# A decoder kernel: another order of work in three head attentions, masks applied after the exponential in two of them, and split one-pass projections in the last

## The chip, the core and the metric

The kernel runs on one core of a Trainium2 chip. The metric is the device time of one execution in microseconds (us). The engines that matter are TensorE (PE; its weight loads are listed as PEld), VectorE (DVE), ScalarE (ACT) and GpSimd (POOL); SyncE (SP) issues transfers. Each engine works through its own list of instructions in order, and the lists wait for one another through semaphores.

## What is computed

The reference is a decoder of two layers on x of shape (32, 128, 256), each block with a layer norm ahead and a residual sum behind. In order: causal self-attention with 16 heads of 16 and rotary positions (the program calls this block l0a), single-head cross-attention (l0x), a top-1 mixture of eight experts (l0f), self-attention with a window of 64 keys (l1a), cross-attention with an RMS norm and rotary positions on query and key (l1x), and a feed-forward with fake quantisation (l1f). The change is in the three head attentions. Cut to that:

```python
dots = jnp.where(i[:, None] < i[None, :], -100000.0, jnp.einsum('bnih,bnjh->bnij', q, k))   # l0a
allowed = (j <= i) & (j > i - WINDOW); scores = scores + window_mask                          # l1a
q = rope(rms_norm(tgt @ Wq), tgt_pos); k, v = split(src @ Wkv); k = rope(rms_norm(k), src_pos)   # l1x
out = softmax(scores) @ v;  x = x + out @ Wo
```

## The kernel before

The six blocks follow one another; x stays in SBUF. A block takes the 32 sequences (128 tokens, one per partition, by 256) one after another in a software pipeline (`pipeline`, L49): every engine has a `body(t, ...)` that names its steps for several sequences, and "iteration t" works on sequence t at stage 0, t-1 at stage 1 and so on. The first five iterations and the last ones are written out, the middle is a loop of four iterations. Nothing but the order within `body` and the semaphores sets who runs when.

`heads_attention` (L128) serves l0a, l1a and l1x. Its stages before are 0 to 4, with SC = 3 (scores) and PV = 4 (weighted values). For one sequence:

- DVE takes mean and variance (`norm_statistics`, L114, L116), POOL adds eps and takes the power -1/2 (L122, L124), DVE normalises (xn, L468), PE turns xn (`turn_x`, L233) and ACT copies it out (L552). For l0a, whose weights are split into a high and a low part in a one-pass format (F32R), DVE also forms the low part of xn (xn_low, L493).
- PE projects query and key (`project_qk`; l0a L246, l1x L250 and L254, l1a L259) and value (`project_v`, L274). l0a does it in three terms, high by high, high by low, low by high. l1a and l1x use full float32.
- l0a and l1x rotate: DVE multiplies by the cosine (L447), POOL by the sine (L589), DVE adds (l0a L477; l1x L479, where the RMS factor comes from POOL's power of 32 columns, L605, and is multiplied in by L432). PE turns the result (`turn_qk`, L285) and ACT copies it to q_t and k_t (L516, L519).
- PE computes the scores of all 16 heads into four banks (`scores`, L296). For l0a and l1a it then adds the mask as one more bf16 product per bank (L303). DVE takes the negative maximum of each bank (L417) and splits it in two parts (L422, L424); PE turns them (`turn_max`, L325), ACT copies (L544).
- PE computes the scores again, keys on the partitions (`scores_turned`): for l0a and l1a it starts each bank with the mask turned (L311, four products of 128x512), then the scores (L318); `add_max` (L334) adds the negative maximum. ACT takes four exponentials (L509), one per bank, into probs_t.
- In the next iteration PE forms the weighted values and the row sums (`weighted_values`, L346) after the next sequence's scores. ACT copies (L531), PE turns (L355), DVE divides (L459, L462), PE turns (L362), ACT copies (L560), PE projects (`project_out`, L368), DVE adds to x (L501). For l0a POOL has added the output bias to x (L596).

The four score banks have no second copy: PE's next `scores` waits for all four exponentials. PE's order within an iteration is scores, weighted_values, project_qk, turn_o, (l1x: turn_qk), turn_max, scores_turned, add_max, turn_x, turn_o_n, project_v, project_out, (l0a: turn_qk). ACT's has xn_t between the first and the second exponential. In l1x the source for key and value comes by two transfers ahead (L212).

The expert weights are split on POOL behind l0a (`split_experts`, L1688, L1692), and l0a's own weights at the start (L1606, L1608).

## Time and profile before

| | |
|---|---|
| median of three runs | 1712.68 us (1711.1 to 1719.55) |
| the profiled execution | 1714.25 us, of which the span from the first to the last instruction is 1711.5 us |
| l0a, first to last L296 | 48.8 to 389.0 us |
| l1a, first to last L296 | 806.3 to 1139.8 us |
| l1x, first to last L296 | 1184.1 to 1501.2 us |
| mean granted PE clock | 0.947 of full speed |

In the rows further down, a timeline line gives the start in us from the start of the span, the length in us, the engine, the line of the kernel, the operation, what it writes and from what, how many instructions were merged, and in brackets how long the engine sat idle before it and who ended that. The lengths of PE lines are modelled and overlap their successors by some tenths, so on PE the distance between two starts is what a step takes.

### The profile page before, as it was taken

Reading aid. Unit: us, or ns where it says so; the run is one execution under the profiler, and the core shown is the slowest. Engines: PE = TensorE matmul, PEld = TensorE weight load, DVE = VectorE, ACT = ScalarE, POOL = GpSimd, SP = SyncE. Lnnn points to the kernel's source line nnn. Section 1 sums busy time; section 2 is a strip of 40 time slices with the busy share of each in tenths; the row PEclk is TensorE's granted clock in tenths of the full one; section 3 lists DMA queues with packets and bytes.
Section 4 is the critical chain, followed back from the end, with each engine's and each line's share of the span. In section 5 each row is a group of like instructions: output and inputs, shape, how many; then the busy total and the mean of one; then the engine's idle time right before and its main releaser. Section 6 shows DMA issues by size and latency. Waiting matters only on the chain. (4 is left out here: it accounts for less than half of the span.)

```text
span 1711.5 us, 45661 instructions
## 1 busy us (share of the span) xinstructions
PE 1464.5 (86%) x16654; PEld 1100.0 (64%) x16654; DVE 1127.2 (66%) x2829; ACT 674.2 (39%) x1590; POOL 534.1 (31%) x652
## 2 busy tenths in 40 slices
PE   2899999997998999997999999985999999822866
PEld 1677777765996777775777777754777777611323
DVE  4777777763776888885444444434776777757987
ACT  0344444432332111111444444432555555533844
POOL 2333323350111111110000000006888888714007
PEclk9999999998999999998999999997999999975987
DMA  7000000000110000000000000000000000010002
GB/s 261 2 2 0 0 0 0 0 2 16 34 31 19 1 0 0 0 0 1 2 1 0 0 0 0 2 2 16 15 12 12 15 12 13 8 51 0 1 7 92
DMA packets 31919, 26.98 MB, mean 16 GB/s; under 512 B 3033, under 2 KB 30177, under 8 KB 31585
## 3 DMA queue, kind: packets, MB, share of 16 engines
q1 hardware_dynamic: 30528, 25.64, 4.6%
q8 instruction: 50, 0.82, 0.2%
q10 hardware_dynamic: 1312, 0.29, 0.1%
q14 instruction: 29, 0.23, 0.0%
HBM read 21.73 MB, written 4.19 MB: 15 GB/s over the span
## 5 line engine op out<-in xcount | busy, mean ns | idle before, releaser
L605 POOL TENSOR_TENSOR l1x_rms<-l1x_sum_sq,minus_half 128x32 f32<-128x32 f32 x32 | 185.1, 5785 | 2.5
L928 DVE SCALAR_TENSOR_TENSOR x_all<-l0f_pair,l0f_weight,x_all 128x256 f32 (+1 forms) x256 | 123.2, 481 | 34.1 <-PE l0f_pair L894 27.0
L501 DVE TENSOR_TENSOR x_all<-l1a_o_bank,x_all 128x256 f32 (+1 forms) x32 | 13.6, 425 | 138.4 <-PE l1a_o_bank L368 138.4
L122 POOL TENSOR_TENSOR l1a_var_eps<-l1a_mean_var,eps 128x1 f32<-128x1 f32 x32 | 6.1, 191 | 315.1 <-DVE l1a_mean_var L116 315.1
L509 ACT ACTIVATE l1a_probs_t<-l1a_scores 128x512 f32<-128x512 f32 x128 | 73.7, 616 | 65.6 <-PE l1a_scores L334 65.6
L509 ACT ACTIVATE l0a_probs_t<-l0a_scores 128x512 f32<-128x512 f32 x128 | 73.7, 617 | 65.1 <-PE l0a_scores L334 65.1
L589 POOL TENSOR_TENSOR l0a_by_sin<-l0a_qk,tables 128x256 f32<-128x256 f32 x64 | 58.3, 930 | 128.0 <-DVE l0a_qk L441 128.0
L417 DVE TENSOR_REDUCE l0a_neg_max<-l0a_scores 128x4 f32<-128x512 f32 x128 | 79.4, 682 | 28.1 <-PE l0a_scores L303 28.1
L417 DVE TENSOR_REDUCE l1a_neg_max<-l1a_scores 128x4 f32<-128x512 f32 x128 | 79.4, 683 | 25.1 <-PE l1a_scores L303 24.8
L894 PE MATMUL l0f_pair<-experts_high,l0f_xn_high 128*128 128x512 f32 x256 | 89.7, 431 | 0.0
L417 DVE TENSOR_REDUCE l1x_neg_max<-l1x_scores 128x4 f32<-128x512 f32 x128 | 79.5, 683 | 8.6 <-PE l1x_scores L296 8.1
L894 PE MATMUL l0f_pair<-experts_low,l0f_xn_high 128*128 128x512 f32 x256 | 80.9, 397 | 0.0
L894 PE MATMUL l0f_pair<-experts_high,l0f_xn_low 128*128 128x512 f32 x256 | 80.5, 395 | 0.0
L509 ACT ACTIVATE l1x_probs_t<-l1x_scores 128x512 f32<-128x512 f32 x128 | 73.0, 608 | 6.8 <-PE l1x_scores L334 6.2
L589 POOL TENSOR_TENSOR l1x_by_sin<-l1x_qk,l_rope 128x256 f32<-128x256 f32 x64 | 61.4, 980 | 45.4 <-ACT l1x_qk L537 45.4
L122 POOL TENSOR_TENSOR l0f_var_eps<-l0f_mean_var,eps 128x1 f32<-128x1 f32 x32 | 6.1, 192 | 204.8 <-DVE l0f_mean_var L116 204.8
L259 PE MATMUL l1a_qk_bank<-l1a_xn_t,L_attn_w_in_sb 128*128 128x128 f32 x512 | 67.2, 286 | 2.1 <-ACT l1a_k_t L519 1.6
L1476 POOL TENSOR_TENSOR x_all<-x_all,l1f_addend 128x256 f32<-128x256 f32 (+1 forms) x32 | 36.0, 1148 | 102.5 <-DVE l1f_addend L1440 102.1
L259 PEld LDWEIGHTS l1a_qk_bank<-l1a_xn_t,L_attn_w_in_sb 128*128 128x128 f32 x512 | 61.3, 196 | 9.0 <-issue 8.0
L501 DVE TENSOR_TENSOR x_all<-l1x_o_bank,x_all 128x256 f32 (+1 forms) x32 | 13.6, 425 | 79.0 <-PE l1x_o_bank L368 79.0
L1008 ACT ACTIVATE l0f_xn_t<-l0f_xn_bank 128x256 f32<-128x256 f32 x32 | 12.3, 385 | 119.2 <-PE l0f_xn_bank L885 119.2
L894 PEld LDWEIGHTS l0f_pair<-experts_high,l0f_xn_low 128*128 128x128 f32 x256 | 48.3, 189 | 11.8
(330 smaller groups left out, 4008.8 us busy)
## 6 DMA issues: line engine op xcount, KB each, us to landing
l0x_c_t<-in_ctx_t SPq DMA_DIRECT2D x32, 128.0 KB, 2.1
l1x_c_t<-in_ctx_t SPq DMA_DIRECT2D x32, 128.0 KB, 2.1
out<-x_all SPq DMA_DIRECT2D x8, 512.0 KB, 2.9
x_all<-in_x SPq DMA_DIRECT2D x1, 3584.0 KB, 13.1
L_experts_sb<-in_L_experts SPq DMA_DIRECT2D x1, 2048.0 KB, 12.1
L_attn_w_in_sb<-in_L_attn_w_in SPq DMA_DIRECT2D x2, 768.0 KB, 9.3
L_xattn_w_in_sb<-in_L_xattn_w_in SPq DMA_DIRECT2D x2, 768.0 KB, 14.6
l1f_down_raw<-in_w_down SPq DMA_DIRECT2D x1, 704.0 KB, 6.8
```

What stands on the lines that cost most here:

```text
L122: pool.tensor_tensor(n.var_eps[:, par, :], n.mean_var[:, par, 1:2], k.eps[:, 0:1], ALU.add).then_inc(n.eps_added, 1)
L259: last = pe.matmul(qk_bank[:, f * S:(f + 1) * S], w_in[:, c, f * P:(f + 1) * P], xn_t[:, par, c, :], start=c == 0, stop=c == KC - 1)
L417: dve.tensor_reduce(neg_max[:, g, :], score_banks[g][:].rearrange("p (j s) -> p j s", j=4), axis=AX.X, op=ALU.max, negate=True).then_inc(m ...
L501: dve.tensor_tensor(seq(x, b), out_p, seq(x, b), ALU.add).then_inc(x_done, 1)
L509: act.activation(probs_t[:, g, :, :].rearrange("p j s -> p (j s)"), score_banks[g][:], ACT.Exp).then_inc(exp_done, 1)
L589: last = pool.tensor_tensor(dst[:, :, :, f, :], src[:, :, :, 1 - f, :], sin[:, :, f, :][:, :, None, :].broadcast_to([P, 2, H, HD // 2]), A ...
L605: pool.tensor_tensor(rms[:], sum_sq[:], k.minus_half[:, 0:2 * H], ALU.pow).then_inc(rms_done, 1)
L894: last = pe.matmul(pair_banks[i][:], xn_part[:, par, c, :], w_experts[w_part][:, c, i * 2 * D:(i + 1) * 2 * D], start=n == c == 0, stop=n ...
L928: dve.scalar_tensor_tensor(seq(x, b), pair_banks[e // 2][:, e % 2 * D:(e % 2 + 1) * D], weight[:, par, e:e + 1], seq(x, b), ALU.mult, ALU. ...
L1008: act.activation(xn_t[:, other, :, :].rearrange("p c t -> p (c t)"), xn_bank[:, 0:D], ACT.Copy).then_inc(xn_t_done, 1)
L1476: pool.tensor_tensor(seq(x, n), seq(x, n), addend[:, s, :], ALU.add).then_inc(x_done, 1)
```

## The change

The diff does five things.

1. All three head attentions get one more stage (XN, PR, QK, SC, PV = 1 to 5). Normalisation and turn_x of a sequence come one iteration after its statistics, the projections one after that. On PE turn_x moves from behind add_max to ahead of project_qk; on DVE xn moves to the front; on ACT xn_t moves ahead of the exponentials.
2. `scores_turned` no longer starts with the turned mask. The exponentials therefore run on unmasked scores, and the hidden ones are removed from probs_t: in l0a by POOL (`affine_select` on each of the four 128x512 tiles, each behind a one-column add that takes the wait), in l1a by DVE (`zero_hidden`, a minimum with a table of 0 and 2, four of 128x512). `weighted_values` waits for these. The mask in the first `scores` (L303) stays.
3. l1x gets split weights and sources: query, key and value in three one-pass terms each. ACT forms c_high, DVE forms xn_low and c_low. xn is turned into the bank of v and of the turned maximum; turn_max waits for xn_low of the same iteration. On DVE the rotation's L432 moves ahead of the fourth maximum.
4. The weights are split by `halve`, one half of the contraction at a time, on POOL: half of the expert weights behind l0a, half behind l0x, those of l1x behind l0f.
5. The table of constants grows by 128 columns (the window as 0 and 2).

`mask_by_dve` is false in all calls. The diff, cut to its core:

```diff
+    XN, PR, QK, SC, PV = 1, 2, 3, 4, 5
     with ExitStack() as ctx:
...
         late = batch_rope is not None
+        by_position = mask is not None and keep is None
...
         xn_t = sb("xn_t", [P, 2, KC, S], F32R if split else F32)
@@ -154,6 +155,10 @@
         if ctx_t is not None:
             c_t = sb("c_t", [P, 2, KC, S])
             c_loaded = [sem(f"c_loaded{i}") for i in range(2)]
...
+        xn_tp = (vm_bank if late else turn_bank)[:, 0:D]
         o_tp, out_p = o_bank[:, 0:D], o_bank[:, D:2 * D]
...
+         sin_done, rot_done, qkt_p_done, qk_t_done, scores_done, max_done, high_done, parts_done,
+         max_p_done, max_t_done, shifted, exp_done, zeroed, pv_done, o_wide_done, o_rows_done,
...
+                    width = 2 * D if ctx_t is None else D
...
+                    if ctx_t is not None:
+                        pe.wait_ge(c_high_done, b + 1)
+                        for n, (left, right) in enumerate(((c_high, w_high), (c_high, w_low),
+                                                           (c_low, w_high))):
+                            if n == 2:
+                                pe.wait_ge(c_low_done, b + 1)
+                            for c in range(KC):
+                                last = pe.matmul(qk_bank[:, D:2 * D], left[:, par, c, :],
+                                                 right[:, c, D:2 * D],
+                                                 start=n == c == 0, stop=n == 2 and c == KC - 1)
...
+                if late:
+                    pe.wait_ge(xn_t_done, upto(b + 2))
+                    if split:
+                        pe.wait_ge(xn_low_done, upto(b + 2))
...
+                    x_high, x_low = (xn_t, xn_low) if ctx_t is None else (c_high, c_low)
+                    terms = ((x_high, w_high), (x_high, w_low), (x_low, w_high))
...
             def scores_turned(b, par):
-                for g in range(HG):
-                    pe.wait_ge(max_done, 4 * b + g + 1)
-                    if mask is not None:
-                        pe.matmul(score_banks[g][:], mask[:],
-                                  k.ident_bf[:, None, :].broadcast_to([P, 4, S]), start=True, stop=True,
-                                  skip_group_check=True)
+                pe.wait_ge(max_done, 4 * b + 4)
...
+                if late:
+                    pe.wait_ge(xn_t_done, upto(b + 4))
+                    if split:
+                        pe.wait_ge(xn_low_done, upto(b + 4))
...
             def weighted_values(b, vbuf):
-                pe.wait_ge(exp_done, 4 * b + 4)
+                pe.wait_ge(exp_done if mask is None else zeroed, 4 * b + 4)
...
             def body(t, phase, live):
-                par, other, sc = phase % 2, (phase - 1) % 2, (phase - SC) % 2
                 if live(SC):
-                    scores(t - SC, sc)
+                    scores(t - SC, (phase - SC) % 2)
                 if live(PV):
-                    weighted_values(t - PV, phase % 4)
-                if live(1):
-                    project_qk(t - 1, other)
+                    weighted_values(t - PV, (phase - PV) % 4)
+                if live(XN):
+                    turn_x(t - XN, (phase - XN) % 2)
+                if live(PR):
+                    project_qk(t - PR, (phase - PR) % 2)
                 if live(PV):
                     turn_o(t - PV)
-                if live(2) and late:
-                    turn_qk(t - 2)
+                if live(QK) and late:
+                    turn_qk(t - QK)
                 if live(SC):
                     turn_max(t - SC)
-                    scores_turned(t - SC, sc)
+                    scores_turned(t - SC, (phase - SC) % 2)
                     add_max(t - SC)
-                if live(0):
-                    turn_x(t, par)
                 if live(PV):
                     turn_o_n(t - PV)
-                if live(1):
-                    project_v(t - 1, other)
+                if live(PR):
+                    project_v(t - PR, (phase - PR) % 2)
                 if live(PV):
                     project_out(t - PV)
-                if live(1) and rotated and not late:
-                    turn_qk(t - 1)
+                if live(PR) and rotated and not late:
+                    turn_qk(t - PR)
             pipeline(pe, body, PV + 1, 4)
...
+            def zero_hidden(b, g):
+                dve.wait_ge(exp_done, 4 * b + g + 1)
+                dve.tensor_tensor(probs_t[:, g, :, :], probs_t[:, g, :, :],
+                                  keep[:, None, :].broadcast_to([P, 4, S]), ALU.min
+                                  ).then_inc(zeroed, 1)
...
+                if live(XN):
+                    b = t - XN
+                    dve.wait_ge(norm.rstd_done, b + 1)
+                    waits(dve, xn_tp_done, b - 1)
+                    dve.tensor_scalar(xn[:, xp, :], seq(x, b), norm.mean_var[:, xp, 0:1],
+                                      norm.rstd[:, xp, :], ALU.subtract, ALU.mult
+                                      ).then_inc(xn_done, 1)
...
+                    for g in range(HG - 1):
+                        head_max(t - SC, g)
...
+                if live(SC):
+                    head_max(t - SC, HG - 1)
+                    max_parts(t - SC)
+                if live(XN) and split and late:
+                    b = t - XN
+                    dve.wait_ge(xn_t_done, b + 1)
+                    waits(dve, v_p_done, b - 1)
+                    dve.tensor_tensor(xn_low[:, xp, :, :].rearrange("p c t -> p (c t)"), xn_tp,
+                                      xn_t[:, xp, :, :].rearrange("p c t -> p (c t)").bitcast(F32),
+                                      ALU.subtract).then_inc(xn_low_done, 1)
...
+                if live(XN) and split and late:
+                    b = t - XN
+                    dve.wait_ge(c_high_done, b + 1)
+                    waits(dve, v_p_done, b - 1)
+                    dve.tensor_tensor(c_low[:, xp, :, :].rearrange("p c t -> p (c t)"),
+                                      c_t[:, xp, :, :].rearrange("p c t -> p (c t)"),
+                                      c_high[:, xp, :, :].rearrange("p c t -> p (c t)").bitcast(F32),
+                                      ALU.subtract).then_inc(c_low_done, 1)
...
+                if live(SC) and keep is not None:
+                    zero_hidden(t - SC, 0)
+                    zero_hidden(t - SC, 1)
                 if live(PV):
                     b = t - PV
                     dve.wait_ge(out_p_done, b + 1)
                     if out_bias is not None:
                         dve.wait_ge(x_biased, b + 1)
                     dve.tensor_tensor(seq(x, b), out_p, seq(x, b), ALU.add).then_inc(x_done, 1)
+                if live(SC) and keep is not None:
+                    zero_hidden(t - SC, 2)
+                    zero_hidden(t - SC, 3)
...
+                if live(XN) and ctx_t is not None and split:
+                    b = t - XN
+                    act.wait_ge(c_loaded[xp], 8 * (b - xp) + 16)
+                    waits(act, v_p_done, b - 1)
+                    act.activation(c_high[:, xp, :, :].rearrange("p c t -> p (c t)"),
+                                   c_t[:, xp, :, :].rearrange("p c t -> p (c t)"), ACT.Copy
+                                   ).then_inc(c_high_done, 1)
...
+                if live(XN):
+                    b = t - XN
+                    act.wait_ge(xn_tp_done, b + 1)
+                    waits(act, v_p_done, b - 1)
+                    act.activation(xn_t[:, xp, :, :].rearrange("p c t -> p (c t)"), xn_tp,
+                                   ACT.Copy).then_inc(xn_t_done, 1)
...
-                if live(0):
-                    act.wait_ge(xn_tp_done, t + 1)
-                    waits(act, v_p_done, t - 1)
-                    act.activation(xn_t[:, par, :, :].rearrange("p c t -> p (c t)"), xn_tp,
-                                   ACT.Copy).then_inc(xn_t_done, 1)
-                if live(SC):
-                    exps(t - SC, 1)
...
+                if live(XN) and out_bias is not None:
+                    b = t - XN
+                    pool.wait_ge(xn_done, b + 1)
+                    pool.tensor_tensor(seq(x, b), seq(x, b), out_bias[:], ALU.add
+                                       ).then_inc(x_biased, 1)
...
+                if live(SC) and by_position:
+                    b = t - SC
+                    for g in range(HG):
+                        pool.wait_ge(exp_done, 4 * b + g + 1)
+                        pool.tensor_tensor(arrived[:, g:g + 1], k.eps[:, 0:1], k.eps[:, 0:1], ALU.add)
+                        pool.affine_select(probs_t[:, g, :, :], probs_t[:, g, :, :], [[0, 4], [1, S]],
+                                           ALU.is_ge, 0.0, base=0, channel_multiplier=-1
+                                           ).then_inc(zeroed, 1)
...
             pipeline(pool, body, 4, 4)
+            if pool_after is not None:
+                pool_after(pool)
...
+            def halve(pool, n, chunks):
+
+                pool.wait_ge(loaded[n][0], 16)
+                for c in chunks:
+                    pool.tensor_copy(high[n][:, c, :], weights[n][:, c, :]).then_inc(halved[n], 1)
+                    pool.wait_ge(halved[n], 2 * c + 1)
+                    pool.tensor_tensor(low[n][:, c, :], weights[n][:, c, :],
+                                       high[n][:, c, :].bitcast(F32), ALU.subtract
+                                       ).then_inc(halved[n], 1)
 
...
+                            pool_after=lambda pool: halve(pool, "L0_experts", [0]))
+                              pool_after=lambda pool: halve(pool, "L0_experts", [1]))
+                    pool_after=lambda pool: halve(pool, "L1_xattn_w_in", range(KC)))
+            heads_attention(nc, "l1a", x, k, w["L1_attn_w_in"], w["L1_attn_w_out"], mask=window, keep=table["keep"],
+            heads_attention(nc, "l1x", x, k, (high["L1_xattn_w_in"], low["L1_xattn_w_in"]),
```

## Rows read from the trace of the kernel before

**Rows 1.** The page: its head and the busy time of each engine.

```profile
span 1711.5 us, 45661 instructions
...
PE 1464.5 (86%) x16654; PEld 1100.0 (64%) x16654; DVE 1127.2 (66%) x2829; ACT 674.2 (39%) x1590; POOL 534.1 (31%) x652
```

**Rows 2.** Busy time in three stretches: first, fourth and fifth block.

```profile
core 0: us, PE busy (x) PEld busy (x) DVE busy (x) ACT busy (x) POOL busy (x), PEclk, DMA share, GB/s
49.00:390.00 341.00, 324.42 (x4593) 243.32 (x4593) 253.28 (x511) 142.73 (x338) 110.42 (x151) 0.99 0.00 1
806.00:1141.00 335.00, 324.08 (x4715) 244.37 (x4713) 145.69 (x362) 146.33 (x368) 20.53 (x56) 1.00 0.00 1
1184.00:1502.00 318.00, 288.19 (x4362) 228.37 (x4365) 224.91 (x483) 182.35 (x428) 262.67 (x179) 1.00 0.04 13
```

**Rows 3.** Timeline of one sequence in the first block (start us, us long, engine).

```profile
201.32 1.17 PE L296 MATMUL l0a_scores<-l0a_k_t,l0a_q_t 32*128 32x128 f32 x32
...
203.39 1.08 PE L346 MATMUL l0a_o_bank<-l0a_probs_t,l0a_v 128*32 128x128 f32 x32
...
206.45 1.03 PE L311 MATMUL l0a_scores<-ident_bf,causal 128*128 128x512 bf16 x4
...
206.96 1.76 POOL L589 TENSOR_TENSOR l0a_by_sin<-l0a_qk,tables 128x256 f32<-128x256 f32 x2 [3.69 <-DVE l0a_qk L441]
...
207.41 1.17 PE L318 MATMUL l0a_scores<-l0a_q_t,l0a_k_t 32*128 32x128 f32 x32
...
208.32 0.66 PE L334 MATMUL l0a_scores<-l0a_neg_max_t,pick 32*128 32x128 f32 x16
...
208.92 0.44 PE L233 MATMUL l0a_turn_bank<-tables,l0a_xn 128*128 128x128 f32 x2
209.00 0.60 ACT L509 ACTIVATE l0a_probs_t<-l0a_scores 128x512 f32<-128x512 f32 x1 [1.90 <-PE l0a_scores L334]
...
212.19 1.17 PE L296 MATMUL l0a_scores<-l0a_k_t,l0a_q_t 32*128 32x128 f32 x32
```

**Rows 4.** Costliest groups by line, POOL, shapes apart: busy us, mean ns.

```profile
L1692 POOL TENSOR_TENSOR experts_low<-L_experts_sb,experts_high 128x2048 fp32r<-128x2048 f32 x2 | 9.1, 4531 | 0.2
...
L122 POOL TENSOR_TENSOR l0a_var_eps<-l0a_mean_var,eps 128x1 f32<-128x1 f32 x32 | 6.1, 191 | 125.8 <-DVE l0a_mean_var L116 125.8
...
L1688 POOL CAST experts_high<-L_experts_sb 128x2048 fp32r<-128x2048 f32 x2 | 4.2, 2122 | 0.0
```

**Rows 5.** POOL's rotation in the first block: ns min/median/max, first and last start.

```profile
L589 POOL TENSOR_TENSOR l0a_by_sin<-l0a_qk,tables x64: 680/910/1192, 35.1 to 371.0; 128x256 f32<-128x256 f32 x64
```

**Rows 6.** Timeline of one sequence in the fourth block.

```profile
902.43 1.17 PE L296 MATMUL l1a_scores<-l1a_k_t,l1a_q_t 32*128 32x128 f32 x32
...
907.95 1.03 PE L311 MATMUL l1a_scores<-ident_bf,window 128*128 128x512 bf16 x4
...
908.90 1.17 PE L318 MATMUL l1a_scores<-l1a_q_t,l1a_k_t 32*128 32x128 f32 x32
...
909.82 0.66 PE L334 MATMUL l1a_scores<-l1a_neg_max_t,pick 32*128 32x128 f32 x16
...
910.98 0.38 ACT L552 ACTIVATE l1a_xn_t<-l1a_turn_bank 128x256 f32<-128x256 f32 x1
911.25 0.60 ACT L509 ACTIVATE l1a_probs_t<-l1a_scores 128x512 f32<-128x512 f32 x1
...
913.24 1.17 PE L296 MATMUL l1a_scores<-l1a_k_t,l1a_q_t 32*128 32x128 f32 x32
```

**Rows 7.** Timeline of one sequence in the fifth block.

```profile
1306.99 1.17 PE L296 MATMUL l1x_scores<-l1x_k_t,l1x_q_t 32*128 32x128 f32 x32
...
1311.01 0.69 DVE L432 TENSOR_TENSOR l1x_qk_rot<-l1x_by_cos,l1x_rms 128x512 f32<-128x512 f32 x1
...
1314.17 5.97 POOL L605 TENSOR_TENSOR l1x_rms<-l1x_sum_sq,minus_half 128x32 f32<-128x32 f32 x1
...
1317.03 1.17 PE L296 MATMUL l1x_scores<-l1x_k_t,l1x_q_t 32*128 32x128 f32 x32
```

More of the change, by code:

```diff
@@ L156, in heads_attention @@
             c_loaded = [sem(f"c_loaded{i}") for i in range(2)]
+            if split:
+                c_high = sb("c_high", [P, 2, KC, S], F32R)
+                c_low = sb("c_low", [P, 2, KC, S], F32R)
+                c_high_done, c_low_done = sem("c_high_done"), sem("c_low_done")
         if rotated:
@@ L208, in load @@
                 def load(b, par):
-                    waits(sp, v_p_done, b - 1)
+                    waits(sp, c_low_done if split else v_p_done, b - 1)
                     src = ctx_t[b] if isinstance(b, int) else \
@@ L279, in turn_qk @@
                 pe.wait_ge(rot_done, b + 1)
-                if not late:
+                if late:
+                    waits(pe, qk_t_done, b)
+                else:
                     pe.wait_ge(xn_t_done, upto(b + 2))
@@ L319, in scores_turned @@
                                   k_t[strip, par, half, c, :], q_t[strip, par, c, :],
-                                  start=mask is None and j == 0, stop=True, skip_group_check=True)
+                                  start=j == 0, stop=True, skip_group_check=True)
             def turn_max(b):
@@ L400, in _, with head_max, max_parts @@
         def _(dve):
+            def head_max(b, g):
+                dve.wait_ge(scores_done, 4 * b + g + 1)
+                waits(dve, parts_done, b)
+                if mask_by_dve:
+                    for j in range(4):
+                        last = dve.tensor_tensor_reduce(
+                            masked[:, g, j, :], score_banks[g][:, j * S:(j + 1) * S], mask,
+                            -1.0, -2 * NEG, ALU.add, ALU.min, neg_max[:, g, j:j + 1])
+                    last.then_inc(max_done, 1)
+                else:
+                    dve.tensor_reduce(neg_max[:, g, :],
+                                      score_banks[g][:].rearrange("p (j s) -> p j s", j=4),
+                                      axis=AX.X, op=ALU.max, negate=True).then_inc(max_done, 1)
+            def max_parts(b):
+                dve.wait_ge(max_done, 4 * b + 4)
+                waits(dve, max_p_done, b)
+                dve.tensor_copy(neg_max_parts[:, :, 0:4], neg_max[:]).then_inc(high_done, 1)
+                dve.wait_ge(high_done, b + 1)
+                dve.tensor_tensor(neg_max_parts[:, :, 4:8], neg_max[:],
+                                  neg_max_parts[:, :, 0:4].bitcast(F32), ALU.subtract
+                                  ).then_inc(parts_done, 1)
+            def zero_hidden(b, g):
[3 more added lines that the diff above has]
+                                  ).then_inc(zeroed, 1)
             def body(t, phase, live):
-                par, other = phase % 2, (phase - 1) % 2
+                par, xp = phase % 2, (phase - XN) % 2
                 if isinstance(t, int) and t == 0:
@@ L489, in body @@
                                       ALU.add).then_inc(v_done, 1)
-                if live(0) and split:
-                    dve.wait_ge(xn_t_done, t + 1)
-                    waits(dve, v_p_done, t - 1)
-                    dve.tensor_tensor(xn_low[:, par, :, :].rearrange("p c t -> p (c t)"), xn_tp,
-                                      xn_t[:, par, :, :].rearrange("p c t -> p (c t)").bitcast(F32),
-                                      ALU.subtract).then_inc(xn_low_done, 1)
+                if live(SC) and keep is not None:
+                    zero_hidden(t - SC, 0)
+                    zero_hidden(t - SC, 1)
                 if live(PV):
@@ L562, in body @@
                 if live(SC):
-                    exps(t - SC, 2)
-                    exps(t - SC, 3)
-                if live(1) and qkv_bias is None:
-                    b = t - 1
-                    if isinstance(t, int) and t == 1:
+                    for g in range(1, HG):
+                        exps(t - SC, g)
+                if live(PR) and qkv_bias is None:
+                    b = t - PR
+                    if isinstance(t, int) and t == PR:
                         act.wait_ge(v_ready, 2)
@@ L1706, in decoder @@
[L1706 to L1711 removed]
+                              rows_of["L0_xattn_bv"], a["ctx_t"], [loaded["L0_xattn_w_in"]],
```

177 lines of the change are left out of this document (74 added, 103 removed).

## The prediction

> **What bounds the kernel now.** I read the page's head first, then busy time by stretch, then one sequence of each head attention on the timeline, then the groups of POOL. PE is busy for 86% of the span [rows 1], but that share hides stages with different limits. In l0a and l1a PE is busy for 324 of 341 and 324 of 335 us, so PE time taken out there can shorten the stage; in l1x it is busy for 288 of 318 us at an unthrottled clock (1.00 granted, that is 2.4 GHz), so there a chain over several engines sets the pace, and POOL is busy for 263 us [rows 2]. l0a takes 10.87 us a sequence (start of one set of scores to the next, 201.32 to 212.19) [rows 3], l1a 10.81 [rows 6], l1x 10.04 [rows 7]. Everything below is the change of these three periods, times 32 sequences.
>
> Two loops share such a period. One is PE's own list. The other is the ring that the single set of score banks forces: scores, maximum on DVE, turned scores, add_max, four exponentials on ACT, next scores. Shorten the first and the second takes over.
>
> **The turned mask goes (l0a, l1a).** The four products start 0.96 us before the turned scores in l0a (206.45 to 207.41) [rows 3] and 0.95 in l1a (907.95 to 908.90) [rows 6]. They lie on both loops. Gain at most 0.96 x 32 = 31 us in l0a, as much in l1a. What is put in their place is the question.
>
> **l0a: POOL's selects.** The next weighted_values start 2.07 us after the scores (201.32 to 203.39) [rows 3]. With a period of 10.87 - 0.96 = 9.91 they would start at 211.23 + 2.07 = 213.30. POOL can begin a sequence's selects when its rotation is over and the first exponential is out. The rotation ends at 208.72 now; turn_x, which moves ahead of the projection, delays it by some 0.3 (0.44 long, its end overlapping the next step), so 209.0; the first exponential, at 209.60 now, comes to about the same moment by losing 0.96 and gaining 0.3 [rows 3]. So POOL has 4.3 us of cover for four groups, 1.07 each. The small add in each costs 0.19 [rows 4], and I allow 0.16 for two handovers: a select may cost 0.72 us before PE waits, and each 0.1 more costs 0.4 us a sequence.
>
> No row shows a select. POOL's rows bound it: a line through the one-column add (0.191) and the subtraction of 2048 columns (4.531) gives 0.19 + 512 x 2.12 ns = 1.27 us for two sources; through the cast (2.122), 0.67 us for one source [rows 4]. A select reads one source, as the cast does, so it is nearest to that; but DVE's work beside it stretches POOL: the rotation's pieces run from 0.680 to a median of 0.910 us, 1.34 times [rows 5], which would make it 0.90. I take 0.8, and keep 0.67 and 1.27 as ends. At 0.8 PE waits 4 x 0.08 = 0.3 us: period 10.2, gain 0.65 x 32 = **21 us**. POOL's other steps (rotation 1.76, the eps add and power, the output bias) still fit in the period. At 0.67 the gain is 31 us; at 1.27 PE waits 2.2 us, period 12.1, a loss of 40 us.
>
> The Trainium skill ("GPSIMD Engine Reference", section on engine selection) speaks against this part: elementwise work belongs on VectorE, GpSimd being about twice as slow with two inputs. Here the subtraction did take 2.1 times the cast on POOL itself [rows 4], and by that price the sum is the slower rival below. The same page (section on performance versus the Vector engine) says that data-dependent branching costs about 12 cycles an element, by which I estimate 5 us for a select and far over 500 us for the stage; no row here shows such a rate.
>
> **l1a: DVE's minimum.** A DVE product of two SBUF operands of 128x512 takes 0.69 us (L432) [rows 7]; four are 2.8 us. DVE is busy for 146 of 335 us, 4.6 us a sequence [rows 2], so 7.4 of 10 fit. Their place decides: the first two wait for exponentials, then comes the sum into x, then the last two, which end some 1.4 us after the next scores start, and weighted_values come at 2.07. Behind them wait xn, the statistics and the next maxima, which then end with their two parts about 0.4 us before PE asks for them. So this is hidden, by little. What shows is the ring: from scores to add_max 7.39 us (902.43 to 909.82), less 0.95, plus 0.3 for turn_x ahead of the projection: 6.74. From add_max to the next scores 3.42 us (to 913.24), which is set by the exponentials; xn_t between them costs 0.27 (910.98 to 911.25) [rows 6], of which I count 0.15 as gained, since the copy of o_t stays: 3.27. Period 10.0, gain 0.8 x 32 = **25 us**. If the minima are late after all, it is as low as nothing.
>
> **l1x: split projections.** They shorten PE's list where PE has 30 us idle [rows 2], so I cost them at nothing; ACT's c_high and DVE's xn_low and c_low (bound: the 0.69 of a product twice as wide) are off the path except for xn_low, for which turn_max waits. The path from L432's start to the next scores is 6.02 us (1311.01 to 1317.03) [rows 7]. In the new order it holds the fourth maximum, the two parts and xn_low ahead of turn_max, about 0.95 more, and loses the wait of turn_x and the place of xn_t, about 0.4: 6.6. L432 itself could start 3.2 after the scores instead of 4.02 [rows 7], which would give 9.8. But it needs POOL's power, which takes 5.97 us and ends at 1320.14, 3.11 after the scores [rows 7]; with a shorter period that end comes as much later. Both balance near 9.9. Gain 0.15 x 32 = **5 us**. Ends: if xn_low and the power are never late, 9.4 and 20 us gained; if the added DVE steps all show, 8 us lost.
>
> **Fill, drain, weights.** One more stage puts a turn_x and its normalisation ahead of the first projection, a bit over 1 us in each of three blocks; the last selects of l0a add 2 us with nothing beside them, the last two minima of l1a 1.5: together **7 us** lost. Splitting weights at other times costs nothing: a half takes 2.1 + 4.5 us of POOL [rows 4] at ends where POOL has nothing due; the last half behind l0a is the one with little cover (up to 3 us if the block's end waits for it). The 64 KB longer table loads beside 30 us of set-up; 0 to 0.5 us.
>
> **The sum.** -21 - 25 - 5 + 7 = -44 us on the profiled execution of 1714.25 us (span 1711.5 plus 2.75 around it), 0.1% over the median of 1712.68: **1670 us**.
>
> **Rivals.** *The selects are wholly hidden* (0.72 or less, for which the cast's 0.67 speaks): -31 - 25 - 5 + 7 = -54, 1660; with the better l1x 1645. *POOL takes the place of the mask*: at the two-source price of 1.27 PE waits at weighted_values in l0a for 2.2 us a sequence, and the sum is +40 - 25 - 5 + 7 = +17, **1731**. For it: the select computes and compares an index per element; DVE runs beside it. Against: it has one source. It decides from a price of 1.14 us (l0a then loses the 23 us that the rest gains); from 1.21 it is slower by over 0.5%. *DVE's minima come late in l1a*: they end after weighted_values are due, or push the next maxima past turn_max; the 25 us are given back, 1695, and with a select near 0.95 besides, no change. For it: only 0.4 us of slack. Against: DVE idles for over half of that stage now. *A select at a branch's rate*: the page's rule above; about 2250 us, chance 0.01.
>
> **How the numbers follow.** Forecast 0.45 (own range 1660 to 1695), selects hidden 0.21, late minima 0.14, POOL the bound 0.19, the branch 0.01. About 0.5% is what a measurement of this kernel can tell from no change. Faster by more than that: 0.45 + 0.21 and a third of the late minima, 0.71; slower: 0.18, most of the POOL case and the branch; the rest, 0.11, is in between. The range goes from the better l1x with hidden selects (1646) to the two-source select (1734).
>
> **What would show it.** In the changed profile: no L311 products; l0a at 10.2 us a sequence, with PE waiting for POOL ahead of L346 by some 0.3; selects of 0.7 to 0.9 us. l1a at 10.0 with ACT's exponentials ending PE's wait ahead of L296, and no wait for DVE ahead of L346. l1x at 9.9, with L432 waiting for POOL's power and turn_max for xn_low. I am wrong if a select costs over 1.1 us, if turn_max in l1a waits for DVE, or if l1x moves by more than half a microsecond either way.

## The result and the profile after

The changed kernel takes **1624.43 us** (median; 1623.79 to 1625.39) against 1714.2 us for the kernel before on the same chip: ratio 0.947, 95% interval 0.945 to 0.950. The prediction had the sign right and the size half: 1670 us, with a range that began at 1646. The profiled execution took 1623.79 us, 90 us less than the one before, where the sum of the steps was 44.

The page of the changed kernel, its head and the three groups that the change added or was to be held up by (busy us, mean ns of one):

```profile
PE 1371.5 (85%) x16585; PEld 1076.4 (66%) x16590; DVE 1211.7 (75%) x3021; ACT 686.2 (42%) x1622; POOL 648.4 (40%) x914
...
L690 POOL TENSOR_TENSOR l1x_rms<-l1x_sum_sq,minus_half 128x32 f32<-128x32 f32 x32 | 175.3, 5477 | 2.5
...
L453 DVE TENSOR_TENSOR l1a_probs_t<-l1a_probs_t,tables 128x512 f32<-128x512 f32 x128 | 85.3, 688 | 51.0 <-ACT l1a_probs_t L580 48.8
...
L680 POOL TENSOR_SCALAR_AFFINE_SELECT l0a_probs_t<-l0a_probs_t 128x512 f32<-128x512 f32 x128 | 82.0, 640 | 0.0
```

TensorE's 1464 us [rows 1] became 1371 us, POOL's 534 became 648. A select takes 0.640 us on average, the minimum on VectorE 0.688, POOL's power in l1x 5.48 (the one in [rows 7] took 5.97). Busy time in the three stretches, to be laid beside [rows 2]:

```profile
core 0: us, PE busy (x) PEld busy (x) DVE busy (x) ACT busy (x) POOL busy (x), PEclk, DMA share, GB/s
49.00:342.00 293.00, 286.60 (x4449) 226.69 (x4453) 230.71 (x509) 144.83 (x338) 204.01 (x391) 1.00 0.00 1
759.00:1060.00 301.00, 288.38 (x4555) 231.53 (x4553) 222.66 (x480) 146.48 (x368) 20.04 (x54) 1.00 0.00 1
1102.00:1411.00 309.00, 271.79 (x4506) 232.03 (x4508) 248.02 (x541) 191.26 (x458) 260.26 (x179) 0.97 0.04 13
```

TensorE is still busy for 98% of l0a (it was 95%) and 96% of l1a. Yet l0a lost 48 us of length, though the four mask products that went were only 0.96 us x 32 = 31 us of TensorE. One sequence of l0a, for [rows 3]:

```profile
200.10 1.17 PE L326 MATMUL l0a_scores<-l0a_k_t,l0a_q_t 32*128 32x128 f32 x32
...
202.17 1.08 PE L374 MATMUL l0a_o_bank<-l0a_probs_t,l0a_v 128*32 128x128 f32 x32
...
205.05 0.69 DVE L503 TENSOR_TENSOR l0a_qk<-l0a_qk_bank,L_attn_bias_sb 128x512 f32<-128x512 f32 x1 [0.52 <-PE l0a_qk_bank L258]
...
205.49 1.17 PE L343 MATMUL l0a_scores<-l0a_q_t,l0a_k_t 32*128 32x128 f32 x32
...
207.63 0.39 ACT L637 ACTIVATE l0a_o_t<-l0a_o_bank 128x256 f32<-128x256 f32 x1
...
207.70 0.69 DVE L548 TENSOR_TENSOR l0a_qk_rot<-l0a_by_cos,l0a_by_sin 128x512 f32<-128x512 f32 x1 [0.27 <-POOL l0a_by_sin L671]
207.75 0.69 POOL L679 TENSOR_TENSOR l0a_arrived<-eps 128x1 f32<-128x1 f32 x1
...
208.14 1.06 PE L396 MATMUL l0a_o_bank<-L_attn_w_out_sb,l0a_o_t 128*128 128x256 f32 x4
...
209.61 1.17 PE L326 MATMUL l0a_scores<-l0a_k_t,l0a_q_t 32*128 32x128 f32 x32
...
210.66 0.63 POOL L680 TENSOR_SCALAR_AFFINE_SELECT l0a_probs_t<-l0a_probs_t 128x512 f32<-128x512 f32 x1
...
211.68 0.54 PE L374 MATMUL l0a_o_bank<-l0a_probs_t,l0a_v 128*32 128x128 f32 x12
```

From scores to scores 9.51 us, where it was 10.87. From the turned scores (L343) to the next scores 4.12 us, where it was 4.78. Output projections (L396) start 0.5 us after the copy of o_t (L637) has started and wait for nothing. The next weighted values (L374) start at 211.68, 0.39 us after the last select has ended. l1a, for [rows 6]:

```profile
904.84 1.17 PE L326 MATMUL l1a_scores<-l1a_k_t,l1a_q_t 32*128 32x128 f32 x32 [0.31 <-ACT l1a_probs_t L580]
...
911.53 0.66 PE L362 MATMUL l1a_scores<-l1a_neg_max_t,pick 32*128 32x128 f32 x16
...
914.60 1.17 PE L326 MATMUL l1a_scores<-l1a_k_t,l1a_q_t 32*128 32x128 f32 x31 [0.31 <-ACT l1a_probs_t L580]
```

9.76 us in place of 10.81; add_max (L362) to the next scores 3.07 in place of 3.42, and the exponentials now end TensorE's wait there.

All runs are compared below by the time from the first to the last start among a stage's score products (L296, L326 and their like), divided by its 31 intervals, and by the device time. The last sequence's own products are in that distance and add 0.03 us to each figure (0.05 in l1x of "after" and e10). The times of "after", e5, e7, e9 and e10 are medians of four executions; e1, e2, e3, e4, e8 and e11 were executed once. The kernel before took 1714 to 1717 us beside them (medians; single executions 1710 to 1720).

| kernel | l0a | l1a | l1x | us |
|---|---|---|---|---|
| before | 10.98 | 10.76 | 10.23 | 1714 |
| after | 9.47 | 9.73 | 10.00 | 1624.4 |
| e1 new order, old masks | 10.30 | 10.59 | 10.13 | 1678.8 |
| e2 old order, new masks | 10.70 | 9.92 | 10.27 | 1684.2 |
| e3 after, o_t later | 9.89 | 9.95 | 10.57 | 1665.3 |
| e11 after, turn_x later | 9.98 | 10.20 | 9.92 | 1650.6 |
| e4 after, selects twice | 13.86 | 9.73 | 9.92 | 1768.9 |
| e5 after, l1x unsplit | 9.52 | 9.73 | 9.99 | 1626.9 |
| e7 after, no mask products | 9.21 | 9.46 | 9.99 | 1610.9 |
| e8 after, fourth select on VectorE | 9.50 | 9.73 | 9.95 | 1626.0 |
| e9 e7, statistics later | 9.22 | 9.15 | 9.93 | 1597.8 |
| e10 e9, fourth select on VectorE | 9.37 | 9.15 | 10.02 | 1606.1 |

These means hold the ends of a stage, which differ between kernels. In the kernel before the last interval of l0a takes 13.32 us; the granted clock over its 371 to 389 us was 0.91. In l1x of the changed kernel the first takes 14.55 (10.36 before); the granted clock was 0.68 over 1102 to 1117 us, and 0.90 over the first 15 us of that stage before. In the middle of a stage (mean of intervals 5 to 26, start to start) l0a takes 10.87 us before, 10.28 in e1, 10.77 in e2 and 9.50 after; l1a 10.81, 10.65, 9.96 and 9.79; l1x 10.22, 9.78, 10.22 and 9.79.

### The profile page after: what moved, and what is told of

It is laid out like the page before. It is cut to its first block and busy times, and to the rows that moved or that the text cites. A ratio compares the mean times of both kernels' runs of the same rounds, so it can differ in the third digit from the quotient of the medians.

```text
span 1621.9 us, 46530 instructions
## 1 busy us (share of the span) xinstructions
PE 1371.5 (85%) x16585; PEld 1076.4 (66%) x16590; DVE 1211.7 (75%) x3021; ACT 686.2 (42%) x1622; POOL 648.4 (40%) x914
## 5 line engine op out<-in xcount | busy, mean ns | idle before, releaser
L690 POOL TENSOR_TENSOR l1x_rms<-l1x_sum_sq,minus_half 128x32 f32<-128x32 f32 x32 | 175.3, 5477 | 2.5
L453 DVE TENSOR_TENSOR l1a_probs_t<-l1a_probs_t,tables 128x512 f32<-128x512 f32 x128 | 85.3, 688 | 51.0 <-ACT l1a_probs_t L580 48.8
L983 PE MATMUL l0f_pair<-L_experts_high,l0f_xn_high 128*128 128x512 f32 x256 | 90.2, 433 | 0.0
L580 ACT ACTIVATE l1a_probs_t<-l1a_scores 128x512 f32<-128x512 f32 x128 | 69.7, 611 | 38.0 <-PE l1a_scores L362 38.0
L580 ACT ACTIVATE l0a_probs_t<-l0a_scores 128x512 f32<-128x512 f32 x128 | 69.3, 603 | 36.8 <-PE l0a_scores L362 36.7
L680 POOL TENSOR_SCALAR_AFFINE_SELECT l0a_probs_t<-l0a_probs_t 128x512 f32<-128x512 f32 x128 | 82.0, 640 | 0.0
L983 PE MATMUL l0f_pair<-L_experts_low,l0f_xn_high 128*128 128x512 f32 x256 | 81.3, 399 | 0.0
L983 PE MATMUL l0f_pair<-L_experts_high,l0f_xn_low 128*128 128x512 f32 x256 | 80.7, 396 | 0.0
L580 ACT ACTIVATE l1x_probs_t<-l1x_scores 128x512 f32<-128x512 f32 x128 | 69.3, 602 | 9.0 <-PE l1x_scores L362 8.3
L983 PEld LDWEIGHTS l0f_pair<-L_experts_low,l0f_xn_high 128*128 128x128 f32 x256 | 48.6, 190 | 11.9
```

The source lines that it names most:

```text
L453: dve.tensor_tensor(probs_t[:, g, :, :], probs_t[:, g, :, :], keep[:, None, :].broadcast_to([P, 4, S]), ALU.min).then_inc(zeroed, 1)
L580: act.activation(probs_t[:, g, :, :].rearrange("p j s -> p (j s)"), score_banks[g][:], ACT.Exp).then_inc(exp_done, 1)
L680: pool.affine_select(probs_t[:, g, :, :], probs_t[:, g, :, :], [[0, 4], [1, S]], ALU.is_ge, 0.0, base=0, channel_multiplier=-1).then_inc(z ...
L690: pool.tensor_tensor(rms[:], sum_sq[:], k.minus_half[:, 0:2 * H], ALU.pow).then_inc(rms_done, 1)
L983: last = pe.matmul(pair_banks[i][:], xn_part[:, par, c, :], w_experts[w_part][:, c, i * 2 * D:(i + 1) * 2 * D], start=n == c == 0, stop=n ...
```

## The experiments

**The two halves apart.** e1 is the changed kernel with the turned mask products back and no selects or minima:

```diff
-                pe.wait_ge(max_done, 4 * b + 4)
+                for g in range(HG):
+                    pe.wait_ge(max_done, 4 * b + g + 1)
+                    if mask is not None:
+                        pe.matmul(score_banks[g][:], mask[:], ...)
```

> The changed kernel with the turned mask back at the head of the second scores in l0a and l1a, and without the selects and the minima: the new order and the split projections alone. Theory A (order and masks each gain in l0a: the order some 0.5 us a sequence, since ACT's copy of o_t no longer comes behind xn_t and the second exponential and PE no longer waits for it; the mask some 0.9): l0a at 10.4 us a sequence, l1a at 10.6, the whole near 1680 us. Rival B (the order is neutral in l0a and l1a, as the prediction took it, and the masks gain all): l0a at 10.9, l1a at 10.8, the whole near 1705.

e2 is the kernel before, with the selects and minima of the change in place of those products:

```diff
+                        pool.affine_select(probs_t[:, g, :, :], probs_t[:, g, :, :], [[0, 4], [1, S]],
+                                           ALU.is_ge, 0.0, base=0, channel_multiplier=-1
+                                           ).then_inc(zeroed, 1)
...
-                    if mask is not None:
-                        pe.matmul(score_banks[g][:], mask[:], ...)
```

> The kernel before in its old order, with the turned mask replaced by POOL's selects in l0a and DVE's minima in l1a, and nothing else changed. Theory A: l0a loses 0.9 us a sequence (to about 10.0), l1a 0.9 (to about 9.9), the whole near 1657 us. Rival B: l0a at 9.5, l1a at 9.7, the whole near 1632.

The order alone gives 38 us and the masks alone 33 (against 1717.0 beside them), both together 90 (against 1714.2). e1 came out near its theory A; e2 met neither of its two: both had the masks alone at 1657 us or less. In l1a the two halves add up (0.17 + 0.84 against 1.03). In l0a they do not: 0.68 + 0.28 against 1.51, and in the middle of the stage 0.58 + 0.10 against 1.37. What ate the masks' gain in l0a under the old order is in TensorE's waits of e2 (total us, times, longest):

```profile
PE l0a_turn_bank L237 <- DVE l0a_xn L473: 22.5, 29, 0.8
PE l0a_o_bank L367 <- ACT l0a_o_t L571: 9.8, 30, 1.1
```

and on the timeline of one sequence of it:

```profile
206.12 0.70 DVE L473 TENSOR_SCALAR l0a_xn<-x_all,l0a_mean_var,l0a_rstd 128x256 f32 x1
...
206.87 0.44 PE L237 MATMUL l0a_turn_bank<-tables,l0a_xn 128*128 128x128 f32 x2 [0.80 <-DVE l0a_xn L473]
...
207.35 0.39 ACT L563 ACTIVATE l0a_xn_t<-l0a_turn_bank 128x256 fp32r<-128x256 f32 x1 [0.66 <-PE l0a_turn_bank L237]
...
208.55 1.13 PE L367 MATMUL l0a_o_bank<-L_attn_w_out_sb,l0a_o_t 128*128 128x256 f32 x4 [0.30 <-ACT l0a_o_t L571]
```

With 0.96 us less on TensorE, turn_x (L237) comes to the front before VectorE has written xn, and waits 0.80 us for it; ScalarE, whose copy of xn_t stands between two exponentials, waits 0.66 with it; o_t comes later, and the output projection waits 0.30 for that. None of these waits is for POOL. In l0a of the kernel before the only wait of TensorE that came back in sequence after sequence was the one for o_t; xn ended 0.05 us before turn_x began at 208.92 [rows 3], by its timeline:

```profile
208.16 0.71 DVE L468 TENSOR_SCALAR l0a_xn<-x_all,l0a_mean_var,l0a_rstd 128x256 f32 x1
...
210.69 1.13 PE L368 MATMUL l0a_o_bank<-L_attn_w_out_sb,l0a_o_t 128*128 128x256 f32 x4 [0.39 <-ACT l0a_o_t L560]
```

The wait comes in 30 of the 32 sequences; from that kernel's waits:

```profile
PE l0a_o_bank L368 <- ACT l0a_o_t L560: 12.7, 30, 1.1
```

**Which part of the order.** Two moves undone, one at a time. e3 puts the copy of o_t behind the second exponential:

```diff
                 if live(SC):
                     exps(t - SC, 0)
+                    exps(t - SC, 1)
                 if live(PV):
...
-                    for g in range(1, HG):
+                    for g in range(2, HG):
```

> The changed kernel with one edit: ACT copies o_t behind the second exponential instead of behind the first, in all three head attentions. Theory A (PE's wait for o_t is what the new order removed): PE waits for ACT ahead of the output projection by 0.3 to 0.5 us again, l0a 0.4 longer a sequence, l1a and l1x 0.2 to 0.3, the whole near 1650 us. If that wait is not what counts: no change, 1624.

e11 puts turn_x behind add_max and its copy behind the first exponential (l0a and l1a), and leaves VectorE's xn at the front:

```diff
-                if live(XN):
+                if live(XN) and late:
                     turn_x(t - XN, (phase - XN) % 2)
...
                     add_max(t - SC)
+                if live(XN) and not late:
+                    turn_x(t - XN, (phase - XN) % 2)
...
                     exps(t - SC, 0)
+                if live(XN) and not late:
+                    copy_xn_t()
+                if live(SC) and not late:
+                    exps(t - SC, 1)
```

> The changed kernel, with two moves of the new order undone in l0a and l1a: TensorE turns xn behind add_max again, and ScalarE copies xn_t behind the first exponential, so that o_t comes behind the second. VectorE's xn stays at the front, and the stage more stays. With the old order and the new masks l0a took 10.70 us a sequence, with the new order 9.47. Theory A (what the order gives in l0a is the place of turn_x and of its copy, which frees o_t): l0a at 10.1 or more, 1645 to 1655 us. Theory B (it is VectorE's early xn, for which turn_x waited 0.80 us in the old order): l0a at 9.8 or less, l1a at 9.9, 1625 to 1640 us.

l0a came out at 9.98, between the two theories: from e2's 10.70 the early xn with the stage more gives 0.72, from there to 9.47 the places of turn_x and its copy give 0.51. The 0.51 is mostly o_t: e3, which moves o_t alone, loses 0.43, of which 0.36 stands ahead of the output projection (it starts 0.59 us behind the last term of v, 215.50 to 216.09, and 0.23 behind it in the changed kernel, 207.91 to 208.14):

```profile
216.09 1.13 PE L396 MATMUL l0a_o_bank<-L_attn_w_out_sb,l0a_o_t 128*128 128x256 f32 x4 [0.19 <-ACT l0a_o_t L638]
```

And e11 waits for o_t in nearly every sequence, as the kernel before did, while the changed kernel has no such wait but one:

```profile
PE l0a_o_bank L396 <- ACT l0a_o_t L645: 12.6, 30, 1.1
```

In l1a e3 loses 0.22 and e11 0.47. e3's 41 us hold 0.57 a sequence of l1x too, twice what was expected: with o_t later there, turn_max waits 34.0 us in all for xn_low, where the changed kernel waits 11.3.

**The selects' price and cover.** e4 does each select of l0a twice:

```diff
+                        pool.wait_ge(twice, 4 * b + g + 1)
+                        pool.tensor_tensor(arrived[:, g:g + 1], k.eps[:, 0:1], k.eps[:, 0:1], ALU.add)
+                        pool.affine_select(probs_t[:, g, :, :], ...).then_inc(zeroed, 1)
```

> The changed kernel with every select in l0a done twice (the second changes nothing), so a group takes some 1.65 us of POOL instead of 0.74. If the cover in the changed kernel is nearly used up (the last select ends just before the weighted values), PE waits about 3.3 us a sequence, l0a is at 12.7, the whole near 1725 us. If POOL had cover to spare beyond that, less: with 1 us to spare 1695.

```profile
PE l0a_o_bank L375 <- POOL l0a_probs_t L686: 85.6, 30, 3.3
```

The cover is used up: 2.85 us of wait a sequence at weighted values, and a period 4.39 us longer, though the four added pairs of add and select are some 0.86 each by their starts, 3.4. The other 1 us goes with TensorE's clock. While TensorE waits in every sequence, the granted clock over l0a is 0.87 in e4 (1.00 in the changed kernel). The low stretches fall on the projections that POOL's rotation waits for. In the sequence below the clock was 0.56 over 219 to 222 us, and from the start of weighted values to VectorE's sum behind the projection it takes 3.97 us (217.95 to 221.92) in place of 2.88 (202.17 to 205.05 in the changed kernel); in the middle of the stage that way takes 4.2 us on average.

```profile
49.00:479.00 430.00, 340.60 (x4467) 264.86 (x4468) 238.82 (x509) 143.77 (x338) 289.10 (x635) 0.87 0.00 1
...
217.95 1.08 PE L375 MATMUL l0a_o_bank<-l0a_probs_t,l0a_v 128*32 128x128 f32 x32 [2.59 <-POOL l0a_probs_t L686]
...
221.92 0.69 DVE L504 TENSOR_TENSOR l0a_qk<-l0a_qk_bank,L_attn_bias_sb 128x512 f32<-128x512 f32 x1 [3.79 <-PE l0a_qk_bank L259]
```

**What bounds the changed kernel.** e7 leaves out the mask products of the first scores as well, so that the maximum goes over all keys; e8 gives the fourth select of l0a to VectorE, as a minimum with a causal table. In l0a that separates TensorE's list from POOL's loop:

```diff
-                if mask is not None and not mask_by_dve:
+                if mask is not None and not mask_by_dve and not (True):
```

> The changed kernel without the four mask products of the first scores in l0a and l1a (the maximum goes over all keys, the selects and minima still zero the hidden ones). They take about 0.96 us of TensorE a sequence. Theory A (TensorE's list is the bound in both): 0.9 us less in each, 1566 to 1575 us. Theory B (other loops bind already: in l0a weighted values, projection, bias, POOL's rotation, four selects, weighted values, which takes just the period of 9.5; in l1a VectorE's minima, sum, xn, statistics and maxima, whose parts end 0.3 us before TensorE asks for them): l0a at 9.3 to 9.5, l1a at 9.3 to 9.5, 1608 to 1620 us.

```diff
-                    for g in range(HG):
+                    for g in range(HG - 1):
                         pool.wait_ge(exp_done, 4 * b + g + 1)
...
+                if live(SC) and mask is not None:
                     zero_hidden(t - SC, 3)
```

> The changed kernel with the fourth group's hidden values in l0a taken out by VectorE (a minimum with a causal table of its own, behind the sum into x) in place of POOL's fourth select. POOL's loop loses 0.86 us (0.64 for the select, 0.22 to the next). Theory A (that loop alone binds l0a): l0a at 8.6 to 8.9, 1597 to 1606 us. Theory B (TensorE's list binds as well, 286.6 of 293 us busy): l0a at 9.2 to 9.4, 1615 to 1625 us.

e7: 1610.9 us, ratio to before 0.939 (0.936 to 0.942). Of 0.96 us taken from TensorE, 0.26 came out in l0a and 0.27 in l1a. In l0a the rest is a new wait for the selects, 0.60 a sequence:

```profile
PE l0a_o_bank L374 <- POOL l0a_probs_t L680: 18.6, 31, 0.9
```

In l1a (waits of e7) it is VectorE: its parts of the maximum, which TensorE now reaches too early, and its minima:

```profile
PE l1a_scores L326 <- ACT l1a_probs_t L580: 11.0, 31, 1.2
PE l1a_o_bank L374 <- DVE l1a_probs_t L453: 8.9, 29, 0.4
PE l1a_vm_bank L354 <- DVE l1a_neg_max_parts L447: 3.6, 20, 0.5
```

e8 changed nothing (1626.0 us, l0a 9.50): with one select fewer TensorE is busy for 280.6 of 285 us of l0a, so its list binds there. By e7 POOL's loop lies only 0.26 us a sequence below it. e9 takes e7 and moves VectorE's statistics from ahead of the four maxima to behind their parts:

```diff
                     head_max(t - SC, HG - 1)
                     max_parts(t - SC)
+                if live(0) and not late:
+                    statistics()
```

> The kernel without the first mask products (1610.9 us), with VectorE's statistics in l0a and l1a moved from ahead of the four maxima to behind their two parts; POOL adds the output bias ahead of rstd. The statistics are 0.6 us of VectorE between xn and the first maximum. Theory A (in l0a POOL's loop binds, in l1a VectorE's way from the sum into x to the parts): l0a unchanged at 9.1 to 9.3 us a sequence, l1a at 9.0 to 9.35 in place of 9.46, 1600 to 1608 us. Theory B (the exponentials' ring binds in l1a): no change, 1608 to 1614 us.

```profile
PE l1a_vm_bank L354 <- DVE l1a_neg_max_parts L447: 0.5, 1, 0.5
```

l1a fell to 9.15, and the wait for the parts is gone but for one. **1597.8 us, ratio 0.933 (0.931 to 0.935): the fastest of all**, ahead of both kernels. e10 adds e8's edit to e9:

> The same with the fourth select of l0a taken over by VectorE's minimum. In the run that did only this to the changed kernel, l0a stayed at 9.50 us: TensorE's list had no room, and the minimum stood ahead of xn and the maxima. Here the mask products are gone and the statistics make room for it. Theory A (POOL's loop was what kept l0a at 9.21 without the mask products): l0a at 8.5 to 8.9, 1583 to 1600 us. Theory B (something else keeps it): l0a at 9.1 to 9.3, as the run beside it.

It met neither theory: l0a came out at 9.37, and the time 8 us above e9 (1606.1; 0.937, 0.935 to 0.940). l0a's 0.14 a sequence is some 4.4 us of that; the rest lies in stages that the edit does not touch, and stays open. TensorE's waits in l0a, in e10 and then in e9:

```profile
PE l0a_o_bank L390 <- DVE l0a_o_n L528: 19.6, 27, 0.8
PE l0a_o_bank L374 <- POOL l0a_probs_t L685: 4.1, 19, 0.7
```

```profile
PE l0a_o_bank L374 <- POOL l0a_probs_t L684: 13.7, 29, 1.0
PE l0a_o_bank L390 <- DVE l0a_o_n L528: 8.1, 25, 0.4
```

The wait for POOL's selects fell, as meant; the wait for VectorE's o_n rose by more. So what TensorE waits for most in e10 is VectorE, whose list the minimum made longer. POOL gave up less than a quarter of its time in selects, in e10 and then in e9:

```profile
L685 POOL TENSOR_SCALAR_AFFINE_SELECT l0a_probs_t<-l0a_probs_t 128x512 f32<-128x512 f32 x96 | 83.3, 867 | 0.0
```

```profile
L684 POOL TENSOR_SCALAR_AFFINE_SELECT l0a_probs_t<-l0a_probs_t 128x512 f32<-128x512 f32 x128 | 92.9, 725 | 0.0
```

Three selects a sequence take 0.867 us each on average, so that they cost POOL as much as four did in the changed kernel (82.0 us). In e8, where the same three ran at other moments, they cost 63.9. What stretched them is in the timeline of e10:

```profile
207.57 0.69 DVE L552 TENSOR_TENSOR l0a_qk_rot<-l0a_by_cos,l0a_by_sin 128x512 f32<-128x512 f32 x1 [0.26 <-POOL l0a_by_sin L676]
207.64 1.12 POOL L685 TENSOR_SCALAR_AFFINE_SELECT l0a_probs_t<-l0a_probs_t 128x512 f32<-128x512 f32 x1
...
208.87 0.64 POOL L685 TENSOR_SCALAR_AFFINE_SELECT l0a_probs_t<-l0a_probs_t 128x512 f32<-128x512 f32 x1
...
209.56 0.68 DVE L453 TENSOR_TENSOR l0a_probs_t<-l0a_probs_t,tables 128x512 f32<-128x512 f32 x1
209.62 1.13 POOL L685 TENSOR_SCALAR_AFFINE_SELECT l0a_probs_t<-l0a_probs_t 128x512 f32<-128x512 f32 x1
```

A select that starts just behind the start of a VectorE product of two SBUF operands takes 1.12 or 1.13 us here, 0.49 more; one that does not, 0.64. In e10 46 of the 96 selects take over 1 us, in e9 25 of 128, in the changed kernel none.

**The split of l1x.** e5 is the changed kernel with l1x's projections in float32:

```diff
-            heads_attention(nc, "l1x", x, k, (high["L1_xattn_w_in"], low["L1_xattn_w_in"]),
+            heads_attention(nc, "l1x", x, k, w["L1_xattn_w_in"],
```

> The changed kernel with l1x's query, key and value projections in float32 as before, unsplit; the new order stays, and the weights are still halved beside other work. Theory A (the one-pass terms are off the path, and the new order gives the 0.2 us a sequence of l1x): 1619 to 1630 us, l1x at 9.8 to 10.1 us a sequence. Theory B (the one-pass terms carry l1x's gain): l1x at 10.2 to 10.4, 1631 to 1640 us.

1626.9 us (1623.4 to 1628.0; ratio 0.949, 0.946 to 0.951), l1x at 9.99: no difference that can be told. Ahead of turn_max TensorE waits for something else in each, first in the changed kernel, then in e5:

```profile
PE l1x_vm_bank L354 <- DVE l1x_xn_low L495: 11.3, 29, 1.1
```

```profile
PE l1x_vm_bank L354 <- DVE l1x_neg_max_parts L447: 12.8, 16, 1.3
```

With the split turn_max waits for xn_low; without it, it waits for the maximum's parts, 12.8 us in all. The one-pass terms shorten a list that is not the bound.

## Why the prediction was wrong in size

**l0a: 21 us forecast, 48 measured** (1.51 x 32; 44 by the middle of the stage). The step that failed is the order, which the sum held at nothing: period 10.87 - 0.96 and 0.3 of wait for selects, 10.2; the 0.3 for turn_x entered only where POOL's cover begins. e1 shows the order worth 0.68 by itself and, laid over the masks, 1.23 (10.70 to 9.47); in the middle of the stage 0.58 and 1.27. Two things stood in the trace of before and were no terms of the sum: the wait of the output projection for o_t, 0.4 us in each sequence, which a shorter list would not remove; and that turn_x began 0.05 us behind the end of xn, so that a list shorter by 0.96 would run into it. So the floor of 9.91 was wrong in both directions: it could not be reached with the masks alone (10.70), and with the order it was passed.

**The select was sized a little too high** (0.8 forecast; 0.64 mean, 0.633 median), and its wait of 0.3 did not come. By its lower end of 0.67, the cast's price, the sum gave 1660, so that this is 10 of the 46 us missed. The stretch of 1.34 that the forecast took from the rotation [rows 5] fell on the small add instead: the one at 207.75 above takes 0.69 beside VectorE's product, where it takes 0.19 otherwise. The cover of 4.3 us was a little long: from the first small add (207.75) to weighted values (211.68) it is 3.9. It sufficed, since a group of add and select costs 0.75 and not 1.07; the last select ends 0.39 us ahead of weighted values, and e7 shows that hardly more than 0.26 of a shorter period fits.

**l1a: 25 us forecast, 33 measured.** The masks alone gave the forecast's whole 0.8 (e2 0.84), and the minima were hidden. Scores to add_max took 6.69 (904.84 to 911.53; 6.74 forecast). The term that was mis-sized is add_max to scores: 3.27 was counted "since the copy of o_t stays"; it was 3.07. The order, which the forecast had at a net cost of 0.15, gives 0.17 to 0.19.

**l1x: 5 us forecast, 7 measured** (0.23 x 32), inside its ends; split at nothing, as e5 shows, and turn_max does wait for xn_low as said. That the sum came so close is in part luck. The 10.04 that was read was one of the short intervals; about one in four took 10.84, and the middle of the stage 10.22 on average. There a sequence gained 0.43 us and not 0.15, and the first interval gave 4.2 us back. The path through POOL's power, by which the 9.9 was reached, is not what held it: VectorE stood idle for the power ahead of L484 (L432 before) twice in the whole stage, 6.6 us in all. TensorE waited for xn_low (11.3 us), the exponentials (11.1) and o_n (10.3); which of them binds was not tried.

**Fill and drain: 7 us lost forecast.** The stages shortened by 48.7, 34.3 and 8.9 us from their first turn_x to the next block's, 92 in all, of which 31 intervals make 86: ahead of and behind them the ends gained 6. From first turn_x to first scores took 18.2 us in l0a (18.5 before), 10.8 in l1a (11.6), 17.5 in l1x (19.0): the stage more did not lengthen them. A loss shows inside the intervals, in l1x, where the first took 4.2 us more than before.

**Rivals.** POOL in the mask's place, a branch's rate and late minima did not come; hidden selects did, and still fell 36 us short, because none of them held a gain from the order in l0a. The Trainium skill ("GPSIMD Engine Reference", section on engine selection) also says that operations with one input run at about line rate on GpSimd; by 0.64 us for 512 columns the trace agrees, and it was this half of the rule that applied.

## What to carry to other kernels

Before a product is taken out of a full engine's list, look who waits closest behind it: what the shorter list will run into is part of the price, and an order that moves those steps out of the way can be worth more than its own run alone shows (in l0a 1.23 us against 0.68). A wait of 0.4 us in every sequence, seen in the waits view though the engine is 95% busy, is a term of the sum. A step handed to another engine is not relieved by count: in e10 three selects cost POOL what four did in the changed kernel, and the engine that took the fourth became the one that TensorE waited for most.

## What the runs showed of the hardware

POOL's instructions and VectorE's products of two SBUF operands hold each other up, by some 0.5 us. In the rows above VectorE's product starts first, and POOL pays: an add of 0.19 us took 0.69, a select of 0.64 took 1.12, each beside a product that itself kept its 0.68 or 0.69. The Trainium skill ("GPSIMD Engine Reference", section on specifications) says that the two share SBUF interfaces and contend where VectorE has two SBUF inputs; these rows agree. The delay does not always fall on POOL. In l0a of the kernel before, POOL's add of the output bias starts 0.11 us ahead of the rotation's sum on VectorE, and there the sum takes 1.21 us, in each of the 32 sequences some 1.2; in the changed kernel, where that add runs at another time, it takes 0.69:

```profile
208.67 0.78 POOL L596 TENSOR_TENSOR x_all<-x_all,L_attn_bo_sb 128x256 f32 x1
208.78 1.21 DVE L477 TENSOR_TENSOR l0a_qk_rot<-l0a_by_cos,l0a_by_sin 128x512 f32<-128x512 f32 x1
```

In these rows the one that started second paid.
